# Attention and gated feed-forward on eight cores: the early residual addition one slot later, the first layer norm's head in pairs, three output tiles added by DMA

**Profile.** One profiled execution on the slowest core, in us unless ns is written; L12 is line 12 of the kernel. 1 busy time (PEld: TensorE's weight loads), 2 busy tenths in 40 slices (PEclk: granted clock), 3 DMA queues, 4 the chain that ended last, 5 costly groups with the idle time before them and its releaser, 6 DMA issues.

```text
span 1373.4 us, 25973 instructions; the slowest of 8 cores (1353.3 to 1373.4 us)
## 1 busy us (share of the span) xinstructions
PE 1300.5 (95%) x8256; PEld 736.5 (54%) x8256; DVE 826.8 (60%) x1458; ACT 573.4 (42%) x1572; POOL 409.5 (30%) x881
## 2 busy tenths in 40 slices
PE   3899999989999999899999999999999999999994
PEld 2477777667667677554444444444444444444442
DVE  5347778778778776475644545545355453226886
ACT  1246666556656665474222222222222222212665
POOL 4114444545555553232110101001010010001776
PEclk9999999999999999999999999999999999999997
DMA  9986888778778877926522222322222112009885
GB/s 195 186 145 108 155 140 150 179 177 182 188 185 183 197 186 244 314 78 199 200 93 77 92 78 92 92 78 93 78 92 92 47 62 77 0 23 345 269 300 228
DMA packets 126517, 202.53 MB, mean 147 GB/s; under 512 B 72720, under 2 KB 78864, under 8 KB 123280
## 3 DMA queue, kind: packets, MB, share of 16 engines
q1 hardware_dynamic: 110400, 175.71, 41.3%
q0 software_dynamic: 15984, 25.17, 14.6%
HBM read 158.91 MB, written 83.89 MB: 177 GB/s over the span
## 4 chain that ended last, share of the span: by engine, by line
PE 84%; DMA 6%; issue 3%; DVE 2%; POOL 2%; ACT 1%; SPq 1%; DVEq 0%; POOLq 0%; ACTq 0%
PE ps_big L315 12%; PE ps_big L439 11%; PE ps_s L427 11%; PE ps_s L439 11%; PE ps_big L427 11%; PE ps_big L341 7%; PE ps_big L303 6%; PE ps_o L498 3%; PE ps_s L498 3%; PE ps_big L324 3%; PE ps_big L498 3%; DMA exr<-xr 2%; PE ps_o L377 2%; DMA wv<-wvT 2%; PE ps_s L360 1%
## 5 line engine op out<-in xcount | busy, mean ns | idle before, releaser
L987 POOL TENSOR_SCALAR pn<-p,rl 128x128 bf16<-128x128 f32 x512 | 180.5, 368 | 304.2 <-DVE rl L595 304.0
L872 ACT ACTIVATE p<-ps_s,nm 128x128 f32<-128x128 f32 x512 | 181.4, 367 | 114.8 <-DVE nm L599 103.9
L341 PE MATMUL ps_big<-wo,zT 128*128 128x512 bf16 x512 | 122.3, 382 | 9.8 <-ACT zT L883 9.8
L303 PE MATMUL ps_big<-wv,xT 128*128 128x512 bf16 x512 | 123.3, 388 | 6.4 <-DMA wv<-wvT 6.4
L685 DVE SCALAR_TENSOR_TENSOR ti<-ti,tg 128x512 f32<-128x512 f32 x64 | 44.2, 690 | 140.8 <-ACT tg L923 140.8
L315 PE MATMUL ps_big<-xT,wk 128*128 128x256 bf16 x1024 | 123.8, 276 | 0.0
L315 PE MATMUL ps_big<-xT,wq 128*128 128x256 bf16 x1024 | 123.1, 275 | 0.0
L315 PEld LDWEIGHTS ps_big<-xT,wk 128*128 128x128 bf16 x1024 | 99.0, 99 | 11.9
L599 DVE TENSOR_REDUCE nm<-ps_s 128x4 f32<-128x512 f32 x128 | 88.4, 690 | 28.2 <-PE ps_s L360 25.6
L315 PEld LDWEIGHTS ps_big<-xT,wq 128*128 128x128 bf16 x1024 | 98.9, 99 | 11.2
L872 ACT ACTIVATION_READ_ACCUMULATOR p<-ps_s,nm 128x1 f32 x512 | 104.4, 204 | 0.0
(11 more groups left out here) (157 smaller groups left out, 2483.3 us busy)
## 6 DMA issues: line engine op xcount, KB each, us to landing
z_scr<-zb SPq DMA_DIRECT2D x32, 512.0 KB, 5.2
h<-x_scr SPq DMA_DIRECT2D x32, 512.0 KB, 6.9
out<-h SPq DMA_DIRECT2D x31, 512.0 KB, 4.2
xin<-x SPq DMA_DIRECT2D x28, 512.0 KB, 7.8
zb<-z_scr SPq DMA_DIRECT2D x24, 512.0 KB, 4.2
xrb<-xr SPq DMA_DIRECT2D x24, 512.0 KB, 3.7
x_scr<-xrb SPq DMA_DIRECT2D x24, 512.0 KB, 2.9
vst<-v_scr SPq DMA_DIRECT2D x64, 128.0 KB, 7.3
```

The source lines that it names most:

```text
L303: mm = t.matmul(bank[:], xT[n % 2][:, ft * 512 + i * 128:ft * 512 + (i + 1) * 128], wv[:, ft * D + half * 512:ft * D + half * 512 + 512], ...
L341: mm = t.matmul(bank[:], zT[u % 2][:, ft * 128:(ft + 1) * 128], wo[:, ft * D + half * 512:ft * D + half * 512 + 512], start=ft == 0, stop= ...
L872: ex = a.activation(p32[G % 2][:, c], psS[G % 2][:, c], AF.Exp, bias=nm[G % 2][:, pk:pk + 1], accum_out=ls[G % 2][:, pk:pk + 1])
L987: op = g.tensor_scalar(pn[G % 2][:, c], p32[G % 2][:, c], rl[G % 2][:, pk:pk + 1], 1.0, AL.mult, AL.mult)
```

**Starting point.**

- time, median of 3 runs: 1371.91 us (1371.59 to 1372.75)
- the profiled execution: 1375.08 us, span of its slowest core 1373.4 us
- spans of the cores: 1366.4, 1358.8, 1353.3, 1367.7, 1360.1, 1373.4, 1373.2, 1358.6 us
- TensorE matmul busy: 1300.5 us (95%)
- VectorE / ScalarE / GpSimd busy: 826.8 (60%) / 573.4 (42%) / 409.5 us (30%)
- chain that ended last: PE 84%, DMA 6%, issue 3%, DVE 2%, POOL 2%

**Computes.**

```python
def _L0_attn_ref(x, Wq, Wk, Wv, Wo, bo):       # N=8, S=4096, D=1024, 16 heads of 64
    q = (x @ Wq.T).reshape(N, S, H, hd).transpose(0, 2, 1, 3)
    k, v = ...                                  # the same with Wk, Wv
    att = jnp.einsum('nqhd,nkhd->nhqk', q, k) 
    att = jax.nn.softmax(att / jnp.sqrt(hd), axis=3)
    out = jnp.einsum('nhqk,nkhd->nqhd', att, v).reshape(N, S, D)
    return out @ Wo.T + bo

def _L0_ffn_ref(x, wf, uf, bf, wi, ui, bi, wc, uc, bc, wo, uo, bo, in_c):
    def step(c, xt):                            # a scan over the 8 rows of the outer axis
        ft = sigmoid(xt @ wf.T + c @ uf.T + bf)
        it = sigmoid(xt @ wi.T + c @ ui.T + bi)
        gt = tanh(xt @ wc.T + c @ uc.T + bc)
        return ft * c + it * gt, None
    c_final, _ = lax.scan(step, c0, x)
    return tanh(x @ wo.T + c_final @ uo.T + bo)

x = x + layernorm(_L0_attn_ref(layernorm(x), ...))
x = x + layernorm(_L0_ffn_ref(layernorm(x), ...))
```

**Change tried.** Three places are touched.

1. Slots: of each early tile the addition on GpSimd moves from slot 8e+5 to slot 8e+6, where it stands behind that slot's `normp` and the rstd of the first layer norm. VectorE's second statistics, half in slot 6 and half in slot 7, stand together in slot 7, and the store and the next z load are issued in slot 7.
2. Head: the tiles go through statistics, apply and flip in pairs; all four flips of block 0 come before the first V group. x has eight buffers rather than four; its loads wait for earlier landings (tiles 2 and 4 for those of 0 and 2, tile 6 for the first half of wv). The zero fill of the three `vst` tiles moves from GpSimd to VectorE, two before the first statistics and one behind the last flip.
3. Output: tiles w = 24, 26 and 27 are added by a DMA on GpSimd's queue that accumulates into `out`, where the early x1 for them was stored (tiles 24 and 26 were added on GpSimd, 27 on VectorE). Tile 31's tanh goes half by half, between ScalarE's applies of tiles 28 and 29, and VectorE takes the statistics of tile 29 between the two halves of tile 30's addition.

```diff
-H_DVE = (3, 7, 11, 15, 19, 23, 27, 28, 29, 31)
+H_DVE = (3, 7, 11, 15, 19, 23, 28, 29, 31)
+H_ACC = (24, 26, 27)
...
+    xhead = [xin[0], xin[1], zb[0], zb[1]] + [at(f"xhead{i}", [128, D], F32, oK1 + 4096 * (i - 4))
+                                              for i in range(4, 8)]
...
# tensor
-        flip1(0)
+        for u in range(4):
+            flip1(u)
         for i, key in enumerate(head_groups()):
-            if i < 7:
+            if 3 <= i < 7:
                 flip1(i + 1)
             group(key)
...
# vector
-        stats1(0)
-        for u in range(8):
-            if u < 7:
-                stats1(u + 1)
-            apply1(u)
-            if u >= 1:
-                flip1_out(u - 1)
-        flip1_out(7)
+        for i in range(2):
+            v.memset(vst[i][:], 0.0).then_inc(s_ms, 1)
+        for u in range(0, 8, 2):
+            for step in (stats1, apply1, flip1_out):
+                step(u)
+                step(u + 1)
+        v.memset(vst[2][:], 0.0).then_inc(s_ms, 1)
...
-                elif G % 8 == 6:
-                    post_stats2_a(e)
                 elif G % 8 == 7:
-                    post_stats2_b(e)
+                    post_stats2(e)
...
             h_add(w, 0)
+            if w == 30:
+                h_stats(29)
             h_add(w, 1)
             if w >= 4 and w - 4 in H_DVE:
                 h_res(w - 4)
-            if w >= 1:
+            if 1 <= w < 30:
                 h_stats(w - 1)
-        h_res(27)
...
# scalar
         h_tanh(30)
+        h_tanh_last(0)
         h_apply(28)
+        h_tanh_last(1)
         h_apply(29)
-        h_tanh(31)
...
# gpsimd
-        for i in range(3):
-            mem = g.memset(vst[i][:], 0.0)
-        mem.then_inc(s_ms, 1)
...
-                elif G % 8 == 5:
+                elif G % 8 == 6:
                     g.wait_ge(p_n1, e + 1)
                     g.wait_ge(d_exr, 16 * (e + 1))
                     g.tensor_tensor(exr[:], exr[:], ez[:], AL.add).then_inc(p_x1, 1)
...
+        def h_acc(w):
+            g.wait_ge(h_ap, w + 1)
+            g.dma_start(out=out_d[28 - w // 4 * 4 + w % 4], in_=hbuf[w % H_RING][:],
+                        accum_op=AL.add).then_inc(d_acc, 16)
...
# sync
         def xload_head(u):
-            if u >= 4:
-                s.wait_ge(s_ap, u - 3)
-            s.dma_start(out=xhead[u % 4][:], in_=x_d[u]).then_inc(d_xh[u % 4], 16)
+            if u == 2:
+                s.wait_ge(d_xh[0], 16)
+            elif u == 4:
+                s.wait_ge(d_xh[2], 16)
+            elif u == 6:
+                s.wait_ge(d_w["V0"], 16)
+            s.dma_start(out=xhead[u][:], in_=x_d[u]).then_inc(d_xh[u], 16)
...
-                if G % 8 == 6:
+                if G % 8 == 7:
                     if e >= 0:
                         early_x1_store(e)
                     if e < 7:
                         early_z_load(e + 1)
```

More of the change, by code:

```diff
@@ L86, in hpos @@
     return hq
-H_DVE = (3, 7, 11, 15, 19, 23, 27, 28, 29, 31)
-H_DONE = [sum((t in H_DVE) == (w in H_DVE) for t in range(w + 1)) for w in range(32)]
+H_DVE = (3, 7, 11, 15, 19, 23, 28, 29, 31)
+H_ACC = (24, 26, 27)
+H_KIND = ["DVE" if w in H_DVE else "ACC" if w in H_ACC else "POOL" for w in range(32)]
+H_DONE = [H_KIND[:w + 1].count(H_KIND[w]) for w in range(32)]
 H_RING = 8
@@ L167, in build @@
              for i in range(8)]
-    xhead = [xin[0], xin[1], zb[0], zb[1]]
+    xhead = [xin[0], xin[1], zb[0], zb[1]] + [at(f"xhead{i}", [128, D], F32, oK1 + 4096 * (i - 4))
+                                              for i in range(4, 8)]
     p32 = [at(f"p32_{i}", [128, 512], F32, oP + 2048 * i) for i in range(2)]
@@ L249, in build @@
     d_c = sem("d_c")
-    d_xh = [sem(f"d_xh{i}") for i in range(4)]
+    d_xh = [sem(f"d_xh{i}") for i in range(8)]
     d_vh = sem("d_vh")
@@ L267, in build @@
     d_ho = [sem(f"d_ho{i}") for i in range(12)]
+    d_acc = sem("d_acc")
     s_ms, s_cst = sem("s_ms"), sem("s_cst")
@@ L526, in stats1a @@
             r = u % 2
-            xi = xhead[u % 4] if u < 8 else xin[r]
+            xi = xhead[u] if u < 8 else xin[r]
             if u < 8:
-                v.wait_ge(d_xh[u % 4], 16 * (u // 4 + 1))
+                v.wait_ge(d_xh[u], 16)
             else:
@@ L773, in h_add @@
             v.wait_ge(s_h, hq + 1)
-            if half == 0 and w >= H_RING and w - H_RING not in H_DVE:
+            if half == 0 and w >= H_RING and H_KIND[w - H_RING] == "POOL":
                 v.wait_ge(h_pp, H_DONE[w - H_RING])
@@ L929, in h_tanh, with h_tanh_last @@
             hb_ = hbuf[w % H_RING]
[L930 to L937, removed]
+            a.wait_ge(h_ev, hpos(hq_xw(w, 1)) + 1)
+            a.activation(hb_[:], hb_[:], AF.Tanh).then_inc(h_th, 1)
+        def h_tanh_last(half):
+            c = slice(half * 512, half * 512 + 512)
+            a.wait_ge(h_ev, hpos(hq_xw(31, half)) + 1)
+            a.activation(hbuf[31 % H_RING][:, c], hbuf[31 % H_RING][:, c], AF.Tanh).then_inc(h_th, 1)
         def h_apply(w):
@@ L1060, in h_out @@
                             AL.add).then_inc(h_pp, 1)
+        def h_acc(w):
+            g.wait_ge(h_ap, w + 1)
+            g.dma_start(out=out_d[28 - w // 4 * 4 + w % 4], in_=hbuf[w % H_RING][:],
+                        accum_op=AL.add).then_inc(d_acc, 16)
+        g.wait_ge(d_ex1, 16 * 8)
         for w in range(31):
@@ L1064, in gpsimd @@
                 h_rstd(w // 2 - 1, w - 2, 2)
-            if w >= 4 and w - 4 not in H_DVE:
+            if w >= 4 and H_KIND[w - 4] == "POOL":
                 h_out(w - 4)
+            elif w >= 4 and H_KIND[w - 4] == "ACC":
+                h_acc(w - 4)
+        h_acc(27)
         h_rstd(15, 30, 1)
@@ L1094, in vload @@
             if u < 3:
-                s.wait_ge(s_ms, 1)
+                s.wait_ge(s_ms, u + 1)
             else:
@@ L1125, in early_x1_store @@
             s.wait_ge(p_x1, u + 1)
-            s.dma_start(out=x1_scr[u], in_=exr[:]).then_inc(d_ex1, 16)
+            home = out_d if 28 - u // 4 * 4 + u % 4 in H_ACC else x1_scr
+            s.dma_start(out=home[u], in_=exr[:]).then_inc(d_ex1, 16)
         def early_xl_store(u):
@@ L1164, in sync @@
             xload_head(u)
-        for i in range(2):
-            s.dma_start(out=qst[i][64:72, :], in_=mq_d).then_inc(d_c, 16)
-            s.dma_start(out=kst[i][64:72, :], in_=mk_d).then_inc(d_c, 16)
+        s.dma_start(out=qst[0][64:72, :], in_=mq_d).then_inc(d_c, 16)
+        s.dma_start(out=kst[0][64:72, :], in_=mk_d).then_inc(d_c, 16)
+        s.dma_start(out=qst[1][64:72, :], in_=mq_d).then_inc(d_c, 16)
         for i in range(4):
@@ L1175, in sync @@
             xload(u)
+        s.wait_ge(s_ap, 8)
+        s.dma_start(out=kst[1][64:72, :], in_=mk_d).then_inc(d_c, 16)
         for u in range(4, 8):
@@ L1286, in sync @@
         for w in range(30):
[L1287 to L1291, removed]
+            if w not in H_ACC:
+                s.wait_ge(h_pd if w in H_DVE else h_pp, H_DONE[w])
+                n, tt = 7 - w // 4, w % 4
+                s.dma_start(out=out_d[n * 4 + tt], in_=h1[w % 12][:]).then_inc(d_ho[w % 12], 16)
+            if w >= 2 and w - 2 + 12 < 32 and w + 10 not in H_ACC:
+                h1_load(w + 10)
         for half in range(2):
-            s.wait_ge(h_pd, H_DONE[31] + half)
+            s.wait_ge(h_pd, 9 + half)
             s.dma_start(out=out_d[3, :, half * 512:half * 512 + 512],
@@ L1298, in sync @@
         for i in range(12):
-            s.wait_ge(d_ho[i], 16 * (len(range(i, 32, 12)) + (i == 7)))
+            s.wait_ge(d_ho[i], 16 * (len([w for w in range(i, 32, 12) if w not in H_ACC])
+                                     + (i == 7)))
+        s.wait_ge(d_acc, 16 * len(H_ACC))
     with nc.allow_low_precision("bf16 matmul operands and attention weights; "
```

**Effect.** Faster: a run takes 0.88% less time than it did.

| | before | after |
|---|---|---|
| time, median | 1372.33 us (1371.59 to 1375.44) | 1359.20 us (1356.45 to 1363.23) |
| ratio after to before | | 0.9912, 95% interval 0.9886 to 0.9939 |
| span of the profiled execution, slowest core | 1373.4 us (core 5) | 1354.9 us (core 6) |
| spans of the eight cores | 1353.3 to 1373.4 us | 1345.2 to 1354.9 us |

The kernel is faster by 12.1 us by the ratio (0.0088 x 1372.33), with an interval of 8.4 to 15.6 us.

A forecast was written before the change was run, and what follows sets the result against it. In the slots, where the change acts most, TensorE was taken to set the pace, stopping only when its feeders fall behind. Slots 11, head 4 and end 1.5 us sum to 16.5 us, so 1355.5 us, range 1347 to 1366 us.

The forecast's parts named there:

- the largest term: Slots: rstd put before GpSimd's addition, which comes one slot later, so VectorE and TensorE wait less; 11 of 19 us back.
- the rstd comes before the addition and the landing has a slot more: Slots: what the change does one slot, about 4 us, later; the remaining wait holds up only normalisations with slack.
- 11 of 19 us: Slots: expected recovery from core 5's 16.4 us of idle TensorE and an estimated 3 us of lower granted clock.
- The 16.4 us of idle TensorE: Slots, core 5: TensorE's idle time over three stretches, 6.64, 6.62 and 3.19 us.
- the slowest core has the most to gain: Whole kernel: cores that stall less in the same run already end at 1353 to 1360 us.
- The head: 4 us foretold: Head: about 6 us lost through the fill on GpSimd; moved into VectorE's wait for x, 4 us gained after 2 us taken back.
- the zero fill on GpSimd stretched the apply to 5.61 us: Head: the fill stretches one VectorE apply, leaving TensorE 4.24 us idle and some matmuls slow; about 6 us lost.
- weights that then come too late may take back 2 us: Head: DMA engines are over 90% busy there, so late weights may cost 2 us of the gain.
- The end: 1.5 us foretold: End: tile 31's tanh no longer behind two applies, three additions fewer on GpSimd and VectorE; 1.5 us, an estimate.

**Why the prediction came out as it did.**

The prediction was 1355.5 us, 16.5 us faster, with a range of 1347 to 1366 us; the kernel took 1359.2 us, 12.1 us faster by the ratio (8.4 to 15.6). Direction and range held, and so did the mechanism of the largest term; the sum was too high by 4.4 us. Its terms were further off than that: 11, 4 and 1.5 us were foretold for slots, head and end, and taken one by one they measure 5.2, 1.9 and 1.9 us, 9.0 in all. The other 3.1 us of the 12.1 belong to no term. They lie within the intervals of the runs, so that the total came out nearer than its two largest terms is partly luck.

**The main cause is the order in GpSimd's list in the slots.** Before, GpSimd's addition `exr<-exr,ez` of an early tile stood ahead of the rstd that VectorE's next apply waits for; when xr landed late, GpSimd waited, VectorE with it, and TensorE ran out of work. The change puts the rstd first. The change of the slots alone takes 5.2 us (3.3 to 7.1) off the time, and VectorE's wait for the rstd falls from 17.4 to 1.9 us as a mean of the cores. A kernel with the same change, but with the addition kept right ahead of the rstd in its new slot, gave nothing: 1.0009 of before (0.9983 to 1.0035), with VectorE's wait for the rstd still 18.0 to 22.6 us on every core, although the wait for xr had fallen from 14.2 to 1.9 us as a mean. So the order is needed, and a landing in time does not replace it. The prediction named both, "the rstd comes before the addition and the landing has a slot more". What the later slot is worth by itself no run shows; with the new order GpSimd still waits 9.1 us for xr.

**The size of that term was off: 11 us foretold, 5.2 us measured.** The prediction took back 11 of 19 us that it read from the slowest core of one execution, and that execution was a long one.
- The 16.4 us of idle TensorE were those of core 5. The mean of the eight cores over the same 281 us (225 to 506 us of the slots) was 11.5 us, and it fell to 6.4 us. The slots became 7.9 us shorter as a mean of the cores, but the profiled execution of before had 1363.9 us as the mean span of its cores, where 32 other runs have 1360.6 and 1361.8 us. Over the runs the change of the slots alone shortens the mean span by 3.9 us.
- The prediction's remark that the slowest core has the most to gain held. Over the runs the change of the slots alone brings the slowest core forward by 7.1 us (1369.1 to 1362.0 us) and the fastest not at all (1351.8 and 1351.7 us). In the profiled executions of the full change the spread between the cores shrank from 20.1 to 9.7 us and did not vanish: GpSimd's wait for xr is still 6.9 us as a mean, and the statistics behind the addition wait 4.0 us for it, up to 6.3 us at once.
- The new order has a price on VectorE that the time does not show. Once the addition and the apply are released by the same rstd they run together, and the apply takes 2.69 us where it takes 0.80 us alone. That is so for three to eight of the eight early tiles of a core. VectorE's busy time over those 281 us rose from 230.0 to 243.4 us as a mean of the cores, for 1.9% more work by TensorE's busy time (269.5 to 274.7 us). Yet in the profiled execution of the full change core 2, with all eight, has slots of 522.9 us, and core 1, with three, 530.2 us.

**The head: 4 us foretold, 1.9 us measured (-0.4 to 4.4), 3.4 us in the first score and 2.5 us in the mean span of the cores.** That the zero fill on GpSimd stretched the apply to 5.61 us and stopped TensorE was right. That the fill was the head's loss, and moving it the gain, was wrong in an instructive way. Moving the fill alone brought the first K matmul 5.7 us forward (61.8 to 56.1 us) and made the kernel 7.5 us slower (5.1 to 10.0): TensorE then reached Q before wq had landed and waited for it on every core, 2.4 to 6.9 us, and wq, the weights of Q, itself landed later: its second half came 76.9 us after its issue in place of 73.4. The pairs and the new order of the x loads with the fill left in place brought wq in after 68.4 us, but TensorE came late, and the kernel was 5.1 us slower. Only together do they gain: wq lands after 71.1 us, and seven of the eight cores do not wait for it (1.6 us on the other, and 1.3 us on one core of the full change). The prediction's "weights that then come too late may take back 2 us" had the mechanism and gave it to the full change, where it hardly occurs. What holds wq back when TensorE is earlier is not shown. The V stores go out earlier by about as much (44.9 and not 50.6 us), but no run moved them alone.

**The end: 1.5 us foretold, 1.9 us in the traces.** From the start of the last matmul to the end it is 17.9 us before and 15.9 us after as means (2.4 us less between the two slowest cores). The first half of tile 31's tanh stands right behind tile 30's, ahead of tile 28's apply, and GpSimd and VectorE have three additions fewer between them; which of these pays is not shown. The full change is 1.9 us shorter than slots and head together in the mean span of the cores over the runs (1353.5 to 1351.6 us), and 3.3 us faster by their ratios, with intervals that overlap.

**What stays open.** The two kernels with half of the head's change have a first score only 1.6 and 2.3 us later than before. Their mean spans are 3.3 and 4.7 us longer and their times 7.5 and 5.1 us. So about half of the loss in the mean arises behind the head, and no run here shows why. Whether the gains of slots and head add up or help each other is not settled: 8.8 us together against a sum of 7.1 us in the time, 8.3 against 6.4 us in the mean span.

**What to carry to other kernels.**

In an engine that runs its list in order, put the small result that another engine waits for ahead of the long operation whose input comes by DMA; moving the long one later, but still ahead of the small result, gave nothing here. Size the gain by the mean of the cores over several runs, and look at the slowest and the fastest core beside it: one execution's slowest core promised 11 us here, and the runs gave 5.2. Taking a stall out of a stage that is fed by DMA can bring the engine to data that has not landed: time the removal by itself before counting it as a gain.

**What the runs showed of the hardware.**

- A VectorE apply (f32 to bf16, 128x1024) that starts 0.2 us behind a GpSimd operation ends only after it: with the addition (241.73 + 2.35 = 244.08) it ended at 244.63, and with the fill at 36.56 it ended at 42.40, 0.55 us behind the fill's end at 41.85. The latter was three separate fills of 1.80 us, and VectorE did not end its apply between them. With the addition it is so at 45 of the 64 early tiles of the eight cores, 2.65 to 2.96 us in place of 0.80. The profile counts the whole stretch as busy time of VectorE. The Trainium skill, "SBUF — State Buffer", section "Who interferes with whom", says that GpSimd's ports are VectorE's second pair, an exclusive lock; against a VectorE instruction in a 2-port mode, which it says a `tensor_scalar` can enter, whoever issues first holds it for the whole instruction. These durations agree with it, save that here VectorE was held over three instructions.
- TensorE's granted clock was lower for the work right behind a wait in the head. Behind 4.24 us without work (core 5, before) it was 0.50, the lower level of 1.2 GHz, and eight matmuls took 3.62 us; behind 3.10 us (core 6, full change) it was 0.59 and they took 3.07 us; at 1.00 eight take 1.89 us. In the kernel with the fill alone it was 0.71 over the 64 matmuls behind a wait of 4.10 us for wq, which took 9.98 us, and 1.00 over the 64 behind a wait of 1.73 us, which took 7.15 us. The longer wait cost about 1.7 times its length there, (4.10 + 2.83) / 4.10, with 9.98 - 7.15 = 2.83 us.
